# Six convolution blocks of the third unit moved one period earlier, and the second feed-forward product's low-rank factors added into its weight tiles

## What was changed

Blocks 0 to 5 of unit 2 are projected and convolved in period 1 instead of period 2: two more in each of chunks 0 and 1 and one more in each of chunks 2 and 3. In chunks 2 and 3 DVE does a third block's taps after the scan's state. In the feed-forward end the two matmuls into bank 7 per tile and the product with B2 at a batch's end go; instead one matmul per tile makes A2·B2 for that tile's weights, DVE adds twice that to the raw w2 tile, and ScalarE and GpSimd split the sum. B2 is loaded once, near the start; a tile's w2 comes one tile later in the stream. The down product signals after each of its four token tiles, DVE takes the final norm's statistics tile by tile, and GpSimd does two of the last four residual adds.

```diff
+AHEAD, AHEAD_AT, X_LEFT = 2, [[0, 1], [2, 3], [4], [5]], [[BLK_B, BLK_C], [], [], [6, 7]]
...
+    own = X_AT[c] if t != AHEAD else X_LEFT[c]
+    return [("x", t, k) for k in own] + ([("x", AHEAD, k) for k in AHEAD_AT[c]] if t == AHEAD - 1 else [])
...
         for o in range(OT):
-            every += [("w1", b, o), ("w3", b, o), ("aux", b, o), ("w2", b, o)]
+            every += [("w1", b, o), ("w3", b, o), ("aux", b, o)]
+            if (b, o) == (0, 0):
+                every.append(("B2", b, o))
+            if o:
+                every.append(("w2", b, o - 1))
         if b + 1 < BATCH:
             every.append(("A", b + 1, 0))
-        every.append(("B2", b, 0))
+        every.append(("w2", b, OT - 1))
...
@@ gpsimd
             norm_scale(("fin", 1))
+            for j in range(2):
+                pool.wait_ge(s_nrm, NC + j + 1)
+                pool.tensor_tensor(acc[:, 1, j, :], x_ch[:, 2, j, :], acc[:, 1, j, :], ALU.add).then_inc(s_finp, 1)
@@ scalar
                 for o in range(OT):
                     if o + 1 < OT:
-                        advance(("w3", b, o + 1))
+                        advance(("aux", b, o + 1))
                     hidden(b, o)
-                    if o + 1 < OT:
-                        advance(("w2", b, o + 1))
+                    if o + 1 == OT and b + 1 < BATCH:
+                        advance(("A", b + 1, 0))
+                        low_high(b + 1)
+                    advance(("w2", b, o))
...
-                advance(("B2", b, 0))
-                if b + 1 < BATCH:
-                    low_high(b + 1)
-                act.wait_ge(f_down, OT * (b + 1))
-                act.activation(wo_h[:, S2, :], bank[7][:], ACT.Copy, scale=2.0).then_inc(f_s2h, 1)
@@ vector
                     if v is not None and c + 1 < NC:
                         state(v, c)
+                    if len(ring) > 2:
+                        taps(*ring[2][1:])
...
+            def with_low_rank(b, o):
+                n = n_tile[b, o]
+                at = PLACE["w2", b, o]
+                dve.wait_ge(f_low2, n)
+                dve.wait_ge(s_raw[at % RAW], 16 * (at // RAW + 1))
+                w2 = raw[:, at % RAW, :]
+                dve.scalar_tensor_tensor(w2, bank[7][:], 2.0, w2, op0=ALU.mult, op1=ALU.add).then_inc(f_w2, 1)
...
                 dve.tensor_tensor(sg[:, 1, :], xp_bank(("w3", b, o))[:], sg[:, 0, :], ALU.mult).then_inc(f_g, 1)
+                with_low_rank(b, o)
...
-                dve.wait_ge(f_s2h, b + 1)
-                part = wo_h[64:96, S2, :]
-                dve.scalar_tensor_tensor(part, bank[7][64:96, :], 2.0, part.bitcast(fp32),
-                                         op0=ALU.mult, op1=ALU.subtract).then_inc(f_s2l, 1)
                 final(b)
@@ tensor, up
+                pe.matmul(bank[7][:], wo_h[:, aux_at(b, o), AUX_A2:AUX_A2 + P], wo_h[:, B2S, :], start=True, stop=True).then_inc(f_low2, 1)
@@ tensor, down
                 for j in range(NC):
-                    products3(bank[3 + j][:], (yT_h[:, y, j, :], yT_l[:, y, j, :]), (wo_h[:, d, :], wo_l[:, d, :]), o == 0, False)
-                a2 = wo_h[:, AUX(o), AUX_A2:AUX_A2 + P]
-                pe.matmul(bank[7][:], a2, yT_h[:, y, :, :].rearrange("p a n -> p (a n)"), start=o == 0, stop=False)
-                pe.matmul(bank[7][:], a2, yT_l[:, y, :, :].rearrange("p a n -> p (a n)"), start=False, stop=o == OT - 1).then_inc(f_down, 1)
+                    products3(bank[3 + j][:], (yT_h[:, y, j, :], yT_l[:, y, j, :]), (wo_h[:, d, :], wo_l[:, d, :]),
+                              o == 0, o == OT - 1).then_inc(f_down, 1)
...
-                pe.wait_ge(f_s2l, b + 1)
-                pe.wait_ge(s_lo, n_lo["B2", b, 0])
-                for j in range(NC):
-                    mm = pe.matmul(bank[3 + j][:], wo_h[:, S2, tok(j)], wo_h[:, B2S, :], start=False, stop=True)
-                mm.then_inc(f_end, 1)
```

More of the change, by code:

```diff
@@ L57, in step_units, with x_slices @@
     return (t if t < NU else None, t - 1 if 1 <= t <= NU else None, t - 2 if 2 <= t <= LAST else None)
+def x_slices(t, c):
+    if t >= NU:
+        return []
+    own = X_AT[c] if t != AHEAD else X_LEFT[c]
+    return [("x", t, k) for k in own] + ([("x", AHEAD, k) for k in AHEAD_AT[c]] if t == AHEAD - 1 else [])
 def step_slices(t, c):
     u, _, w = step_units(t)
-    xs = [("x", u, k) for k in X_AT[c]] if u is not None else []
+    xs = x_slices(t, c)
     gs = [("gate", w, k) for k in G_AT[c]] if w is not None else []
@@ L66, in step_slices @@
     if c < 2:
-        for n in range(4):
+        for n in range(max(len(xs), len(gs))):
             out += xs[n:n + 1] + gs[n:n + 1]
@@ L182, in build @@
         n_ssq = n_rs = n_rstd = table((u, s) for u in range(NU) for s in range(2))
-        blocks = table((u, k) for u in range(NU) for k in X_ORDER)
+        blocks = table((u, k) for kind, u, k in STREAM if kind == "x")
         s_tap0, s_csl = sem("s_tap0"), sem("s_csl")
@@ L193, in build @@
         s_red, s_rs, s_acc = sem("s_red"), sem("s_rs"), sem("s_acc")
-        n_tap = table((u, k, i) for u in range(NU) for k in X_ORDER for i in range(TAPS - 1))
+        n_tap = table((u, k, i) for u, k in blocks for i in range(TAPS - 1))
         n_std = table((u, c) for u, c in scan if 0 < c < NC - 1)
@@ L210, in build @@
         f_silu, f_g, f_hi, f_lo, f_down = sem("f_silu"), sem("f_g"), sem("f_hi"), sem("f_lo"), sem("f_down")
-        s_aux = sem("s_aux")
-        f_s2h, f_s2l, f_end = sem("f_s2h"), sem("f_s2l"), sem("f_end")
+        f_low2, f_w2, s_finp = sem("f_low2"), sem("f_w2"), sem("s_finp")
         n_tile = table((b, o) for b in range(BATCH) for o in range(OT))
@@ L301, in conv_of, with w2_at, aux_at @@
             return x_ch[:, u % 3, k, :] if k < CT else b_ch[:] if k == BLK_B else c_ch[:, u % 2, :]
-        AUX = lambda o: 2 + o % 2
+        def w2_at(b, o):
+            return (OT * b + o) % 2
+        def aux_at(b, o):
+            return 2 + (OT * b + o) % 2
         LOW = lambda b: 4 + b
-        B2S, S2 = 6, 7
+        B2S = 6
         block = ctx.enter_context(nc.Block())
@@ L427, in store @@
                 for j in range(NC):
-                    sp.wait_ge(s_fin, NC * b + j + 1)
+                    if b and j < 2:
+                        sp.wait_ge(s_finp, j + 1)
+                    else:
+                        sp.wait_ge(s_fin, j + 1 if b == 0 else NC + j - 1)
                     sp.dma_start(out[b, j * P:(j + 1) * P, :], acc[:, b, j, :]).then_inc(s_out, 16)
@@ L452, in low @@
                 elif kind == "w2":
-                    d = k % 2
+                    d = w2_at(a, k)
                     pool.tensor_tensor(wo_l[:, d, :], src, wo_h[:, d, :].bitcast(fp32), ALU.subtract).then_inc(s_lo, 1)
                 elif kind == "aux":
-                    d = AUX(k)
+                    d = aux_at(a, k)
                     pool.wait_ge(s_lo, n_lo["w3", a, k])
@@ L459, in low @@
                         pool.wait_ge(s_rstd, n_rstd[NU - 1, 1])
[L460 to L464, removed]
-                else:
-                    row = wo_h[96:128, B2S, :]
-                    pool.wait_ge(s_lo, n_lo["w2", a, OT - 1] if a + 1 == BATCH else n_lo["A", a + 1, 0])
-                    pool.tensor_tensor(row, raw[96:128, n % RAW, :], row.bitcast(fp32), ALU.subtract).then_inc(s_lo, 1)
+                    rows = wo_h[32:64, d, 0:AUX_A2 + P]
+                    pool.tensor_tensor(rows, raw[32:64, n % RAW, 0:AUX_A2 + P], rows.bitcast(fp32), ALU.subtract).then_inc(s_lo, 1)
+                    pool.wait_ge(s_lo, n_lo[what])
+                else:
+                    rows = wo_h[64:96, B2S, :]
+                    pool.wait_ge(s_lo, n_lo["aux", a, k])
+                    pool.tensor_tensor(rows, raw[64:96, n % RAW, :], rows.bitcast(fp32), ALU.subtract).then_inc(s_lo, 1)
+                    pool.wait_ge(s_lo, n_lo[what])
             def advance(what):
@@ L555, in _ @@
                         norm_scale(("fin", 0))
-                    advance(("w2", b, o))
+                    advance(("aux", b, o))
+                    if o:
+                        advance(("w2", b, o - 1))
                     if b == 0 and o == 2:
@@ L560, in _ @@
                         norm_scale(("mid", 1))
-                advance(("B2", b, 0))
-                pool.wait_ge(s_lo, n_lo["B2", b, 0])
+                advance(("w2", b, OT - 1))
             norm_scale(("fin", 1))
+            for j in range(2):
+                pool.wait_ge(s_nrm, NC + j + 1)
+                pool.tensor_tensor(acc[:, 1, j, :], x_ch[:, 2, j, :], acc[:, 1, j, :], ALU.add).then_inc(s_finp, 1)
         @block.scalar
@@ L591, in high @@
                         d = B2S
-                        if a:
-                            act.wait_ge(f_end, a)
-                    else:
[L595 to L599, removed]
+                    elif kind == "aux":
+                        d = aux_at(a, k)
+                        if n_tile[a, k] > 2:
+                            act.wait_ge(f_low2, n_tile[a, k] - 2)
```

(76 more changed lines are left out.)

## The computation

```python
def block(x):                                   # x: (2, 512, 512) fp32
    x = x + layernorm(mamba(layernorm(x)))      # 128 heads of 64, 8 groups, chunks of 128 tokens
    return x + layernorm(ffn(layernorm(x)))

# mamba: proj = x @ in_proj.T; x, B, C = silu(causal 4-tap conv of proj's channels);
#        chunked scan; y * silu(gate); rms norm by group; @ out_proj.T
def _lora_linear(x, w, a, b):
    base = jnp.einsum('bsd,od->bso', x, w)
    low = jnp.einsum('bsr,or->bso', jnp.einsum('bsd,rd->bsr', x, a), b)
    return base + low * 2.0
def ffn(x):                                     # 512 -> 1376 -> 512, rank 16
    g = jax.nn.silu(_lora_linear(x, w1, a1, b1)) * _lora_linear(x, w3, a3, b3)
    return _lora_linear(g, w2, a2, b2)
```

## Baseline

| what | value |
|---|---|
| time, median of 3 runs (lowest to highest) | 1921.78 us (1913.68 to 1925.17) |
| the profiled execution: time; span | 1921.83 us; 1920.0 us |
| PE busy | 1825.8 us, 95% |
| DVE; ACT; POOL busy | 71%; 68%; 41% |
| share of PE in the chain that ended last | 79% |
| period 1 (from one `cb` product on DVE to the next) | 92.58 to 166.29 us |
| period 2, likewise | 166.29 to 265.75 us |
| granted clock, 40 to 160 us | 0.91 |

### Its profile

How to read it: one execution, slowest core, us unless ns; L and a number is a source line. 1 busy time by engine, 2 the same in 40 slices (tenths; PEclk the granted TensorE clock), 3 DMA queues, 4 the chain that set the end, 5 groups by cost and what they waited for, 6 DMA issues and landing times.

```text
span 1920.0 us, 28006 instructions
## 1 busy us (share of the span) xinstructions
PE 1825.8 (95%) x9936; PEld 1478.1 (77%) x9936; DVE 1361.3 (71%) x2124; ACT 1300.2 (68%) x2528; POOL 783.8 (41%) x632
## 2 busy tenths in 40 slices
PE   6788999999999999999999999999999999799897
PEld 5566888888878888888878787878787877678685
DVE  4578878787778777877888788777877876542312
ACT  3677868696868676867686768777876864243332
POOL 2132534353434343534344444434443443355452
PEclk9899999999999999999999999999999999899998
DMA  3435433343335333533352425242524253034341
GB/s 119 145 96 164 131 119 96 119 135 119 99 122 146 105 119 112 156 105 119 99 168 100 124 99 167 99 125 99 168 87 124 86 169 89 17 99 114 111 120 57
DMA packets 134250, 222.96 MB, mean 116 GB/s; under 512 B 11616, under 2 KB 65632, under 8 KB 125664
## 3 DMA queue, kind: packets, MB, share of 16 engines
q1 hardware_dynamic: 134112, 221.17, 36.9%
HBM read 215.88 MB, written 5.24 MB: 115 GB/s over the span
## 4 chain that ended last, share of the span: by engine, by line
PE 79%; ACT 11%; DVE 4%; issue 3%; POOL 2%; DMA 1%; SPq 0%; POOLq 0%; DVEq 0%; ACTq 0%
PE bank L1249 21%; PE bank L1251 20%; PE bank L1250 20%; PE bank L1306 5%; ACT pm L646 4%; PE bank L1316 4%; PE bank L1288 3%; PE bank L1298 3%; ACT sg L676 1%; ACT sw_h L578 1%; POOL yT_l L487 1%; ACT L632 1%; DMA raw<-w_stream 1%; PE bank L1274 1%; ACT x_ch L627 1%
## 5 line engine op out<-in xcount | busy, mean ns | idle before, releaser
L449 POOL TENSOR_TENSOR sw_l<-raw,sw_h 128x512 fp32r<-128x512 f32 x334 | 433.0, 1302 | 811.9 <-ACT sw_h L578 811.8
L1249 PE MATMUL bank<-xT_h,sw_h 128*128 128x512 f32 x1336 | 549.7, 411 | 7.5 <-DVE x_ch L945 3.9
L1251 PE MATMUL bank<-xT_l,sw_h 128*128 128x512 f32 x1336 | 526.0, 394 | 0.0
L1250 PE MATMUL bank<-xT_h,sw_l 128*128 128x512 f32 x1336 | 525.2, 393 | 0.0
L857 DVE SCALAR_TENSOR_TENSOR x_ch<-bank,cpar,x_ch 128x511 f32<-128x511 f32 (+2 forms) x384 | 287.1, 748 | 116.2 <-ACT x_ch L627 107.2
L646 ACT ACTIVATE pm<-pm,gs 128x128 f32<-128x128 f32 x1024 | 320.2, 394 | 0.0
L1249 PEld LDWEIGHTS bank<-xT_h,sw_h 128*128 128x128 f32 x1336 | 254.4, 190 | 71.2 <-issue 17.5
L1250 PEld LDWEIGHTS bank<-xT_h,sw_l 128*128 128x128 f32 x1336 | 254.8, 191 | 57.0 <-issue 7.4
L1251 PEld LDWEIGHTS bank<-xT_l,sw_h 128*128 128x128 f32 x1336 | 253.7, 190 | 55.5
L1249 PE MATMUL bank<-wo_h,yT_h 128*128 128x512 f32 x600 | 242.4, 404 | 13.0 <-POOL yT_l L487 13.0
L627 ACT ACTIVATE x_ch<-bank,cpar 128x512 f32<-128x512 f32 x128 | 99.2, 775 | 209.3 <-PE bank L1251 209.1
(11 more groups left out here) (116 smaller groups left out, 2546.5 us busy)
## 6 DMA issues: line engine op xcount, KB each, us to landing
raw<-w_stream SPq DMA_DIRECT2D x352, 256.0 KB, 4.8
pm<-css SPq DMA_DIRECT2D x64, 1024.0 KB, 4.8
ebc<-ecs SPq DMA_DIRECT2D x96, 256.0 KB, 4.4
raw<-f_stream SPq DMA_DIRECT2D x92, 256.0 KB, 2.9
acc<-x_in SPq DMA_DIRECT2D x8, 256.0 KB, 4.8
gsd<-acc SPq DMA_DIRECT2D x2, 1024.0 KB, 4.9
gs<-gsd SPq DMA_DIRECT2D x16, 128.0 KB, 4.7
x_ch<-x_in SPq DMA_DIRECT2D x8, 256.0 KB, 6.0
```

What stands on the lines that cost most here:

```text
L449: pool.tensor_tensor(sw_l[:, d, :], src, sw_h[:, d, :].bitcast(fp32), ALU.subtract).then_inc(s_lo, 1)
L1249: pe.matmul(to, lh, rh, start=first, stop=False)
L1250: pe.matmul(to, ll, rh, start=False, stop=False)
L1251: return pe.matmul(to, lh, rl, start=False, stop=last)
```

## A guess before measuring

TensorE was taken to bound most of the kernel, with period 1 a relay between TensorE and DVE. About 15 us from the feed-forward end and 2 from the scan gave 1921.8 - 17, about 1904 us, range 1893 to 1914.

## Timing with the edit

The edit saved 0.73% of the run time.

The changed kernel took 1905.90 us (median of 7 runs, 1903.76 to 1908.88) against 1920.02 us for the kernel before over all its runs beside it; the ratio is 0.9927 (95% interval 0.9913 to 0.9942), 14 us less. The prediction was 1904.

The account below looks back on a forecast made before the run.

Parts of the forecast that it names:

- The feed-forward end: Feed-forward tiles, change of batch and kernel's end: fewer matmuls and shorter relays save about 15 us together.
- Fewer matmuls: Feed-forward end: 44 matmuls and those with B2 out, 22 in; 30 fewer at 0.22 us save about 6.7 us.
- The kernel's end: After the last bank 7 matmul: shorter relay saves 4.7 us, GpSimd's adds about 1, late last down product costs 1.3.
- The stall foreseen for the last tile's weights: Kernel's end: the last down product waits for DVE's sum, the copy and the low part, about 1.3 us lost.
- The change of batch: Between batches: auxiliary-tile stall up to 4.0 us and B2 relay go, last w2 tile queues; about 4 us net saved.
- the new stall for the last w2 tile: Change of batch: the last w2 tile queues behind the next batch's low-rank copy; counted within about 4 us net saved.
- The moved blocks: Scan: six blocks, 16 us of TensorE; period 2 returns perhaps 13, period 1 pays perhaps 11, net gain about 2 us.
- The forecast's other side: Period 1 pays 16 us, period 2 returns 5, tiles are delayed; about 1929 us, no separate chance given.
- its third condition: Feed-forward tiles, in the slower case: DVE's additional product delays each tile's down product by 0.5 us.

## Review

### Why the time came out as forecast, and which term of the sum was wrong

The change as a whole took 14 us off (1920.02 to 1905.90 us, ratio 0.9927), where 17 were forecast. The main cause is the feed-forward end: alone it took the kernel to 1900.82 us, 18.0 us less than the 1918.78 beside it. The six moved blocks are not a part of the gain: alone they took it to 1923.07 us, 4.8 us more by the ratio of 1.0025. That the total came out near the forecast is in part luck: two errors of opposite sign, 3 us too little for the feed-forward end and 7 too much for the blocks, partly cancelled.

**The feed-forward end was forecast at 15 us and gave 18.** The mechanism was as forecast; the terms were these.

- *Fewer matmuls.* 30 fewer at 0.22 us were put at 6.7 us. The unit price is right: with two matmuls per tile added to the new feed-forward end, the kernel took 10.3 us more for 44, and a tile 9.30 us instead of 8.85. By the counts in the traces 17 of the 30 went from the two stretches of tiles (some 3.9 us) and 13 from the change of batch and the end (2.9 us). The two stretches of tiles became 7.2 us shorter (5.3 and 1.9). In batch 1 a tile went from 9.07 to 8.84 us, one matmul's price. In batch 0 about 3 us more came out than that price explains. Three things in the trace make this up: a wait of 1.0 us for an auxiliary tile went, a wait for DVE's `xT_l` fell from 1.2 to 0.5 us, and TensorE, at a granted clock of 0.98 before and 1.00 after, was busy 1.7 us less than the 8 matmuls fewer of this stretch account for. The stretch took 91.06 us with the new feed-forward end alone and 96.31 with the blocks alone, so these 3 us belong to the new feed-forward end; why they went with it was not tested.
- *The kernel's end.* The relay (engines that wait for one another in turn) over bank 7, ScalarE, DVE and the B2 product, the statistics beside the down product, GpSimd's two adds and the late last weight tile were put at 4.4 us in sum; from the last gate product to the end it is 20.84 us before and 16.19 after, 4.65 less. The four matmuls with B2 there, 0.9 us, stood in this term and in that of the fewer matmuls, so they were counted twice. The stall foreseen for the last tile's weights, 1.3 us, is there with 1.20.
- *The change of batch.* 4 us were forecast and 6.1 came (32.33 to 26.24 us). The wait of 4.0 us for the next batch's first auxiliary tile and the B2 relay went as expected, and the new stall for the last w2 tile (2.6 us) came as expected. The difference is mostly in the bookkeeping: the 6 matmuls fewer in this stretch, 1.4 us, stood in the term above. Change of batch and end together gave 10.7 us; their two terms and the price of their 13 matmuls make 11.3. What came beyond the forecast lies in batch 0's tiles.

**The moved blocks were forecast as a gain of 2 us and are a loss of 5: this step failed.** The forecast let period 1, in which the first unit is scanned, pay 11 us and period 2, from which the blocks were taken, give back 13, out of 16 us of TensorE work (six blocks of 12 matmuls). That idle time would take up only a part of the work was right; both sizes were off. With the blocks alone moved, period 1 went from 73.71 to 88.75 us and period 2 from 99.46 to 89.09, so 15 were paid and 10 came back. The forecast's other side, that period 1 pays all 16 us and period 2 returns only 5, came nearly true in its first half; its third condition, that DVE's additional product delays each feed-forward tile by 0.5 us, did not: a tile became shorter.

- *Why period 1 paid nearly the full price.* Its four chunks, from one chunk's masked scores on DVE to the next's, took 16.7, 20.9, 18.4 and 17.2 us before and 23.2, 23.3, 23.5 and 19.2 in the changed kernel. In chunk 0, where two blocks came, TensorE stood for 2.0 us before and does not stand at all now (busy 23.18 of 23.18 us), so what the idle time did not hold was paid in full. No run tried another order in chunks 0 and 1.
- *Why chunk 2 paid more than the full price.* One block, 2.7 us of matmuls, cost 5.1 here: work was put into a chunk in which TensorE stood, but not at the place where it stood. In the order of TensorE a block's projections came ahead of the chunk's y products (the scan's output), and the wait for the scan's state, with DVE in between, comes behind them; it was 2.97 us before and 2.98 after. And ScalarE took the block's silu ahead of the next chunk's exponentials, stood 6.48 us for its taps, and DVE then waited 1.87 us for the exponentials. When the third block of chunks 2 and 3 was put behind the state product on TensorE and behind the exponentials on ScalarE, with the same work, TensorE's wait for the state was 0.20 us, DVE's for the exponentials was gone, chunk 2 took 18.8 us instead of 23.5, and the kernel 1900.62 us, a ratio of 0.9906 to the kernel before against the changed kernel's 0.9927. Period 1 then pays 9.6 us, near the 11 of the forecast, and period 2 gives back as much: together they take 173.12 us, against 179.23 in the changed kernel and 173.17 before. It is still no gain over leaving the blocks where they were (1900.82 us).
- *What the clock has to do with it.* Behind the wait of 2.98 us the granted clock was 0.53 over the next 3.35 us, near its lower level of 1.2 GHz, and the matmuls started 0.43 us apart; from 159.4 us it was 1.00, the level of 2.4 GHz, with 0.23 us from start to start. "TensorE: Matmul & The Clock Gate" of the Trainium skill, in its section "Wait — 56ns, not 53.3ns?", gives 426.7 and 215.7 ns for 512 columns at the two levels; the trace agrees with the first and is some 5% above the second, and the sums here use the trace. The 4.7 us of chunk 2 are made up by the two changes of order, 2.7 us on TensorE and 1.9 on ScalarE, and need no clock.
- *Why period 2 gave back less.* Its chunks 1 and 2 were forecast to become relays, and did, more than was allowed for. They went from 25.3 and 27.0 us, in which TensorE had no idle time, to 21.1 and 22.5, in which it was busy for 18.4 and 21.4, in chunk 2 at a granted clock of 0.85. The lower clock is not what holds chunk 2: with the third blocks of period 1 put behind, the same chunk ran at 1.00 and TensorE was busy for only 18.9 us, yet it took 22.2. No run changed period 2's order, so which wait would have to go to bring back the missing 3 us or so stays open.

TensorE's 95% busy share says nothing on any of this; it is 95% before and after. The page "Perfetto Trace Analysis" of the Trainium skill, under "Identifying the Most-Contended Engine", calls matmul busy time no good measure of how close a kernel is to its roofline, because matmuls are pipelined. In this trace it misleads for one more reason: the same chunk's matmuls count as 18.9 us of busy time at a granted clock of 0.91 and as 17.0 at 1.00.

### What to carry to other kernels

Idle time of the bounding engine is filled only by work that is issued where the engine waits. Before moving work into a period with slack, find in the timeline which instruction waits there, and put the work right ahead of that one and behind what the other engines need first, in the order of every engine that the work passes: of the 4.7 us that this gave in one chunk here, 2.7 came by TensorE's order and 1.9 by ScalarE's. In a stretch where TensorE is busy without a gap, a matmul taken out is worth its spacing (0.22 us here), so folding a low-rank product into the weights pays for each matmul saved even at the price of one more vector operation per tile. Time the parts of a change apart: here one part hid a quarter of the other's gain.

### What was not expected of the hardware

A wait of TensorE of 2.98 us was followed by a granted clock of 0.53 over 3.35 us; where the wait was 0.20 us the clock stayed at 1.00. What a lower clock costs shows in chunk 0 of period 1 with the moved blocks, where TensorE has no gap: the same 119 matmuls in three profiles (the changed kernel, the blocks alone, the third block behind):

```profile
91.52:114.70 23.18, 23.18 (x119) 17.97 (x118) 17.95 (x30) 15.89 (x34) 8.31 (x6) 0.94 0.40 124
...
93.19:117.06 23.87, 23.87 (x119) 18.41 (x118) 17.95 (x31) 15.90 (x34) 8.33 (x6) 0.91 0.42 131
...
94.86:117.20 22.34, 22.34 (x119) 17.35 (x118) 17.95 (x30) 15.91 (x34) 8.33 (x6) 0.98 0.42 131
```

The start of period 1, reached by the same instructions, varied from 88.89 to 92.58 us between profiles, nearly as much as the moved blocks cost: in a single profile such a stretch has to be set aside before two kernels' times are compared.
